# The values' bias added where the attention's outputs are split, loads and chunks spread, and integers written by ScalarE

## The edit

1. The bias of the values is added to the transposed attention outputs as they are split into two parts (ScalarE by a bias of its activation, VectorE by one more operand). The products with Wo, their sums, the matmul that spreads the row and its copy go; the output's bias is loaded to all partitions by a broadcasting load.
2. The bias additions to x by GpSimd, the maxima and the rounding of the weights are put at other steps; the first two no longer wait for the outputs.
3. ScalarE scales Wk and Wv itself as it writes their high parts. GpSimd keeps the low part of Wk (scaling, then subtraction), VectorE takes that of Wv in one operation.
4. The loads of the feed-forward weights are cut in halves and put at steps 5 to 13.
5. For h, and for the first three groups of x, ScalarE writes the scaled values as 16-bit integers into the place of the result, and VectorE clips both sides in one operation, in place.

```diff
-        WT_STEPS = {27: (0,), 29: (1,), 31: (2, 3)}
+        WT_STEPS = {26: (0,), 28: (1,), 30: (2,), 31: (3,)}
...
-        WS_STEPS = {-2: 2, 0: 3}
...
-        BO_STEP, CLIP_STEP = 8, 8
+        CLIP_STEP = 8
...
-        XB_STEPS = {9: (0, 0), 10: (0, 1), 13: (1, 0), 14: (1, 1), 20: (2, 0), 21: (2, 1), 22: (3, 0), 25: (3, 1)}
-        PAD_STEP, WSCALE_STEP = 12, 23
-        WMAX_STEPS = {14: (0, 0, 3), 15: (0, 3, 6), 16: (1, 0, 3), 17: (1, 3, 6), 22: (2, 0, 2)}
-        ROUND_STEPS = {24: (0, 0, 3), 25: (0, 3, 6), 26: (1, 0, 3), 27: (1, 3, 6), 28: (2, 0, 1), 29: (2, 1, 2)}
+        XB_STEPS = {5: (0, 0), 7: (0, 1), 8: (1, 0), 13: (1, 1), 18: (2, 0), 20: (2, 1), 21: (3, 0), 25: (3, 1)}
+        PAD_STEP, WSCALE_STEP = 12, 22
+        WMAX_STEPS = {14: (0, 0, 3), 15: (0, 3, 6), 16: (1, 0, 3), 17: (1, 3, 6), 19: (2, 0, 2)}
+        ROUND_STEPS = {23: (0, 0, 3), 24: (0, 3, 6), 25: (1, 0, 3), 26: (1, 3, 6), 27: (2, 0, 1), 28: (2, 1, 2)}
+        LOAD_STEPS = {5: (0, 0), 6: (0, 1), 7: (1, 0), 9: (1, 1), 10: (2, 0), 13: (2, 1)}
...
# GpSimd
-            def weights_scaled(c):
...
-            def value_bias(quarter):
...
-            def value_bias_sum(quarter):
...
-            def weights_low(c):
...
+            def wk_low(c):
+
                 cols = slice(c * WC, (c + 1) * WC)
+                pool.wait_ge(w_hi, 3 * c + 1)
+                pool.wait_ge(wk_lo, c)
+                nc.gpsimd.tensor_scalar(Wstage["Wk"][:, :, cols], Wstage["Wk"][:, :, cols], WSCALE, 0.0,
+                                        ALU.mult, ALU.add).then_inc(wk_scaled, 1)
+                pool.wait_ge(wk_scaled, c)
+                nc.gpsimd.tensor_tensor(W16["Wk"][1][:, :, cols], Wstage["Wk"][:, :, cols], W16["Wk"][0][:, :, cols],
+                                        ALU.subtract).then_inc(wk_lo, 1)
...
# ScalarE
-            act.dma_start(bo_row[:, :], bo.rearrange("(a n) -> a n", a=1)).then_inc(bo_in, 16)
+            act.dma_start(bo_all[:, :], bo.rearrange("(a n) -> a n", a=1).broadcast_to((P, DM))).then_inc(bo_in, 16)
...
-                        act.wait_ge(w_scaled, 2 * c + i - 1)
+                        act.wait_ge(w_in[c], 48)
...
-                nc.scalar.activation(oT[0][:, n % SLOTS, :], turned_view(n)[:, :], ACT.Copy).then_inc(ot_hi, 1)
+                nc.scalar.activation(oT[0][:, n % SLOTS, :], turned_view(n)[:, :], ACT.Identity,
+                                     bias=bv_sb[:, n % SLOTS:n % SLOTS + 1]).then_inc(ot_hi, 1)
...
-                nc.scalar.activation(half_chunk(h, g), half_chunk(h, g), ACT.Copy, bias=ROUND, scale=scales[:, 3:4]).then_inc(hr_done, 1)
+                nc.scalar.activation(half_chunk(hq, g).bitcast(i16), half_chunk(h, g), ACT.Copy, scale=scales[:, 3:4]).then_inc(hr_done, 1)
...
# VectorE
-                nc.vector.tensor_tensor(oT[1][:, n % SLOTS, :], turned_view(n)[:, :], oT[0][:, n % SLOTS, :],
-                                        ALU.subtract).then_inc(ot_lo, 1)
+                nc.vector.scalar_tensor_tensor(out=oT[1][:, n % SLOTS, :], in0=turned_view(n)[:, :],
+                                               scalar=bv_sb[:, n % SLOTS:n % SLOTS + 1], in1=oT[0][:, n % SLOTS, :],
+                                               op0=ALU.add, op1=ALU.subtract).then_inc(ot_lo, 1)
...
+                if (g - 1) in W_STEPS:
+                    weight_low(W_STEPS[g - 1], "Wv", 2, wv_lo)
...
+            def clipped(dst, done):
+
+                nc.vector.tensor_scalar(dst, dst.bitcast(i16), QMAX, -QMAX - 1.0, ALU.min, ALU.max).then_inc(done, 1)
...
-                integers(half_chunk(hq, g), half_chunk(h, g), hc_done, g + 1, hq_done, between=g - 2 if g >= 2 else None)
+                clipped(half_chunk(hq, g), hq_done)
+                if g >= 2:
+                    output(g - 2)
```

More of the change, by code:

```diff
@@ L60, in build @@
 def build(nc, x, ctx_in, Wq, bq, Wk, bk, Wv, bv, Wo, bo, clip_x, clip_down, w_gate, w_up, w_down, out):
-    f32, f16, bf16 = mybir.dt.float32, mybir.dt.float16, mybir.dt.bfloat16
+    f32, f16, bf16, i16 = mybir.dt.float32, mybir.dt.float16, mybir.dt.bfloat16, mybir.dt.int16
     ALU, ACT, X = mybir.AluOpType, mybir.ActivationFunctionType, mybir.AxisListType.X
@@ L83, in build @@
         bv_sb = sb("bv_sb", [P, SLOTS], f32)
-        bo_row = sb("bo_row", [1, DM], f32)
         bo_all = sb("bo_all", [P, DM], f32)
@@ L115, in build @@
         Wo16 = [sb(f"Wo_{part}", [P, SLOTS, DM], f16, attn) for part in ("hi", "lo")]
-        bv_wo = sb("bv_wo", [P, 2, 2, DM], f32, attn)
-        diag = bv_wo[:, 0, 0, :].rearrange("p (i c) -> p i c", i=KT)
+        spare = sb("spare", [P, 2, 2, DM], f32, attn)
+        diag = spare[:, 0, 0, :].rearrange("p (i c) -> p i c", i=KT)
         xh = sb("xh", [P, TP, DM], f32, attn)
@@ L139, in build @@
         w_int = {n: sb(f"{n}_int", [P, IT * DM], bf16, late)[:, :] for n in ("gate", "up")}
-        w_int["down"] = bv_wo[:, :, :, :].rearrange("p a i c -> p (a i c)")[:, DM:].bitcast(bf16)
+        w_int["down"] = spare[:, :, :, :].rearrange("p a i c -> p (a i c)")[:, DM:].bitcast(bf16)
         late.close()
@@ L174, in build @@
         x_in = [sem(f"x_in{p}") for p in range(PAIRS)]
-        ctx_in_s, bias_in, bo_in, clip_in, wo_in, ffn_w_in = sem("ctx_in_s"), sem("bias_in"), sem("bo_in"), sem("clip_in"), sem("wo_in"), sem("ffn_w_in")
+        ctx_in_s, bias_in, bo_in, clip_in, wo_in, ffn_w_in, wd_in = (
+            sem("ctx_in_s"), sem("bias_in"), sem("bo_in"), sem("clip_in"), sem("wo_in"), sem("ffn_w_in"), sem("wd_in"))
         w_in = [sem(f"w_in{c}") for c in range(WCHUNKS)]
         w_first = {n: sem(f"{n}_first") for n in ("Wq", "Wk", "Wv")}
-        bv_times, bo_chain = sem("bv_times"), sem("bo_chain")
         stored = sem("stored")
         ident_done, consts_done = sem("ident_done"), sem("consts_done")
-        w_scaled, w_hi, wq_lo, wkv_lo, wo_hi, wo_lo = sem("w_scaled"), sem("w_hi"), sem("wq_lo"), sem("wkv_lo"), sem("wo_hi"), sem("wo_lo")
-        bias_cols, bias_scaled, clip_exp_done, bo_summed, bo_psum, bo_done = sem("bias_cols"), sem("bias_scaled"), sem("clip_exp_done"), sem("bo_summed"), sem("bo_psum"), sem("bo_done")
+        wk_scaled, w_hi, wq_lo, wk_lo, wv_lo, wo_hi, wo_lo = (
+            sem("wk_scaled"), sem("w_hi"), sem("wq_lo"), sem("wk_lo"), sem("wv_lo"), sem("wo_hi"), sem("wo_lo"))
+        bias_cols, bias_scaled, clip_exp_done = sem("bias_cols"), sem("bias_scaled"), sem("clip_exp_done")
         stats_done, rstd_done, ln_done, xb_done = (
@@ L215, in build @@
         xr_done, xr_late, xq_done, xqT_psum, xqT_done = sem("xr_done"), sem("xr_late"), sem("xq_done"), sem("xqT_psum"), sem("xqT_done")
-        gate_done, up_done, sil_done, h_done, hr_done, hc_done, hq_done = (
-            sem("gate_done"), sem("up_done"), sem("sil_done"), sem("h_done"), sem("hr_done"), sem("hc_done"), sem("hq_done"))
+        gate_done, up_done, sil_done, h_done, hr_done, hq_done = (
+            sem("gate_done"), sem("up_done"), sem("sil_done"), sem("h_done"), sem("hr_done"), sem("hq_done"))
         down_done, y_done, res_done, res_late = sem("down_done"), sem("y_done"), sem("res_done"), sem("res_late")
@@ L350, in late_load @@
                     sp.dma_start(x_sb[:, p * TP:(p + 1) * TP, :], x_v[:, p * TP:(p + 1) * TP, :]).then_inc(x_in[p], 16)
[L351 to L357, removed]
+                if g in LOAD_STEPS:
+                    which, half = LOAD_STEPS[g]
+                    if which == 2:
+                        sp.dma_start(wd_f[:, half, 0:I], w_down[half * P:(half + 1) * P, :]).then_inc(wd_in, 16)
+                    else:
+                        dst, w = ((wg_f, w_gate), (wu_f, w_up))[which]
+                        t0, t1 = ((0, 3), (3, IT - 1))[half]
+                        sp.dma_start(dst[:, t0:t1, :], w[t0 * P:t1 * P, :].rearrange("(t p) n -> p t n", p=P)).then_inc(ffn_w_in, 16)
+                        if half:
+                            sp.dma_start(dst[0:ILAST, IT - 1, :], w[(IT - 1) * P:I, :]).then_inc(ffn_w_in, 16)
             def turn_probabilities(n, hd):
@@ L468, in add_bias @@
                 if pair == 0:
-                    pool.wait_ge(bo_done, 1)
-                    pool.wait_ge(out_added, 2 * i + 2)
-                elif i == 0:
+                    pool.wait_ge(bo_in, 16)
+                    pool.wait_ge(ln_done, 1)
+                else:
                     pool.wait_ge(ln_pool, 2 * pair)
@@ L508, in _ @@
             pool.dma_start(clips[:, 1:2], clip_down.rearrange("(a n) -> a n", a=1)).then_inc(clip_in, 16)
-            weights_scaled(1)
             def split(n, hd):
@@ L532, in step @@
                 if g in W_STEPS:
[L533 to L551, removed]
+                    wk_low(W_STEPS[g])
                 if g in LN1_STEPS:
@@ L624, in weights_hi @@
                     else:
-                        act.wait_ge(w_scaled, 2 * c + i - 1)
+                        act.wait_ge(w_in[c], 48)
                     nc.scalar.activation(W16[n][0][:, :, cols], Wstage[n][:, :, cols], ACT.Copy,
```

(36 more changed lines are left out.)

## The program it belongs to

```python
def attention(q, k, v):                      # k = v = context, q = layernorm(x)
    qh, kh, vh = q @ Wq + bq, k @ Wk + bk, v @ Wv + bv     # split into 16 heads of 64
    scores = where(causal, -inf, einsum('bnhd,bmhd->bhnm', qh, kh))
    att = softmax(scores / sqrt(64))
    return einsum('bhnm,bmhd->bnhd', att, vh) @ Wo + bo

def act_quant(x, clip):                      # one scale for the whole tensor
    scale = sigmoid(clip) * max(abs(x)) / 127
    return clip_to(round(x / scale), -128, 127) * scale

x = x + attention(layernorm(x), ctx, ctx)
xq = act_quant(layernorm(x), clip_x)
h = act_quant(silu(xq @ wq(w_gate).T) * (xq @ wq(w_up).T), clip_down)
out = x + h @ wq(w_down).T                   # wq: the same integers with one scale per row
```

## Baseline

| | before |
|---|---|
| median of 3 runs | 313.65 us |
| profiled execution: time | 315.54 us |
| its span | 313.7 us |
| TensorE matmul busy | 267.0 us (85%) |
| VectorE busy | 238.9 us (76%) |
| GpSimd busy | 214.1 us (68%) |
| ScalarE busy | 198.3 us (63%) |
| chain that ended last | PE 43%, POOL 21%, DVE 17%, DMA 6%, issue 5%, ACT 5% |

### Its profile

The page is one execution under the profiler, slowest core; times in us unless marked ns, Lnnn a source line. Parts: engine busy times, 40 slices in busy tenths (PEclk is TensorE's granted clock), DMA queues, the critical chain, the costliest instruction groups (busy, mean ns, idle before and its releaser), DMA issues.

```text
span 313.7 us, 7989 instructions
## 1 busy us (share of the span) xinstructions
PE 267.0 (85%) x3010; PEld 193.6 (62%) x3014; DVE 238.9 (76%) x477; ACT 198.3 (63%) x539; POOL 214.1 (68%) x267
## 2 busy tenths in 40 slices
PE   5888987389679999889999999999999589896642
PEld 4656655358548878668788778887786243343431
DVE  3768779537937788498788799788858638996996
ACT  3578888427526777286786667788722359985900
POOL 3569999938938996677779788986762416560352
PEclk9999999959959999999999999999999769999998
DMA  7936946956913599337568747458780000000123
GB/s 244 359 112 135 153 101 143 218 109 144 208 33 69 70 137 169 69 74 100 101 99 115 151 80 97 69 88 123 115 170 0 0 0 3 0 0 1 42 94 134
DMA packets 93236, 32.38 MB, mean 103 GB/s; under 512 B 82357, under 2 KB 92942, under 8 KB 93198
## 3 DMA queue, kind: packets, MB, share of 16 engines
q1 hardware_dynamic: 93084, 31.86, 52.3%
q10 hardware_dynamic: 50, 0.01, 0.0%
q0 software_dynamic: 64, 0.00, 0.0%
HBM read 9.45 MB, written 2.10 MB: 37 GB/s over the span
## 4 chain that ended last, share of the span: by engine, by line
PE 43%; POOL 21%; DVE 17%; DMA 6%; issue 5%; ACT 5%; SPq 1%; POOLq 0%; DVEq 0%; ACTq 0%
PE bank L1104 24%; POOL prob L522 8%; POOL prob L519 5%; PE bank L1160 4%; PE pv L1104 4%; DVE hq L1042 4%; DMA xT<-x 3%; PE bank L1337 3%; PE bank L1209 3%; DVE y L1084 2%; DVE peaks L1061 2%; ACT prob L654 2%; DMA probT<-prob 1%; PE bank L1151 1%; PE pv L1127 1%
## 5 line engine op out<-in xcount | busy, mean ns | idle before, releaser
L522 POOL TENSOR_TENSOR prob<-prob 128x480 f16<-128x480 f32 x64 | 70.6, 1104 | 5.3
L654 ACT ACTIVATE prob<-bank,exp_bias 128x120 f32<-128x120 f32 x256 | 71.5, 362 | 2.1
L519 POOL TENSOR_SCALAR prob<-prob 128x480 f16<-128x480 f32 x64 | 39.3, 614 | 32.8 <-ACT prob L654 32.3
L851 DVE TENSOR_REDUCE bank<-bank 128x4 f32<-128x480 f32 x64 | 39.2, 658 | 20.9 <-PE bank L1160 20.7
L1104 PE MATMUL bank<-xT,Wq_hi 128*128 128x512 f16 x128 | 40.1, 397 | 7.5 <-DMA xT<-x 6.6
L1104 PE MATMUL bank<-Wo_hi,oT_hi 128*128 128x256 f16 x128 | 35.4, 276 | 1.0 <-DVE x_sb L894 0.9
L1104 PE MATMUL bank<-Wo_lo,oT_hi 128*128 128x256 f16 x128 | 35.3, 276 | 0.0
L1104 PE MATMUL bank<-Wo_hi,oT_lo 128*128 128x256 f16 x128 | 35.2, 275 | 0.0
L1104 PEld LDWEIGHTS pv<-v_hi,probT 120*128 120x128 f16 x512 | 27.4, 99 | 4.5 <-DMA probT<-prob 0.7
L669 ACT ACTIVATE k_hi<-bank,bk_sb 128x240 f16<-128x240 f32 x32 | 14.9, 465 | 24.2 <-PE bank L1104 24.2
L1104 PE MATMUL pv<-v_hi,probT 120*128 120x65 f16 x512 | 29.7, 195 | 0.5 <-DMA probT<-prob 0.3
(11 more groups left out here) (173 smaller groups left out, 742.8 us busy)
## 6 DMA issues: line engine op xcount, KB each, us to landing
x_sb<-in_x SPq DMA_DIRECT2D x4, 512.0 KB, 3.7
out<-y SPq DMA_DIRECT2D x8, 256.0 KB, 2.1
Wk_stage<-in_L_xattn_Wk SPq DMA_DIRECT2D x4, 256.0 KB, 5.9
Wv_stage<-in_L_xattn_Wv SPq DMA_DIRECT2D x4, 256.0 KB, 6.0
Wq_stage<-in_L_xattn_Wq SPq DMA_DIRECT2D x4, 256.0 KB, 6.2
Wo_f<-in_L_xattn_Wo SPq DMA_DIRECT2D x1, 1024.0 KB, 8.8
probT<-prob SPq DMA_TRANSPOSE x64, 3.2
ctx_sb<-in_ctx SPq DMA_DIRECT2D x4, 240.0 KB, 3.7
```

Of the source, the lines that this page charges most:

```text
L519: nc.gpsimd.tensor_scalar(prob16[:, ring, hd, 0, :, 0:SK], prob[:, ring, hd], 1.0, 0.0, ALU.mult, ALU.add).then_inc(split_hi[hd], 1)
L522: nc.gpsimd.tensor_tensor(prob16[:, ring, hd, 1, :, 0:SK], prob[:, ring, hd], prob16[:, ring, hd, 0, :, 0:SK], ALU.subtract).then_inc(spli ...
L654: last = nc.scalar.activation(prob[:, ring, hd, u], S_bank[hd][:, u * SK:(u + 1) * SK], ACT.Exp, bias=exp_bias[:, ring, hd, u:u + 1], scal ...
L851: nc.vector.tensor_reduce(S_bank[hd][:, 4 * SK:4 * SK + 4], S_bank[hd][:, 0:4 * SK].rearrange("p (u k) -> p u k", u=4), X, ALU.max).then_i ...
```

## Timing with the edit

Change in run time: -6.2%.

The kernel after takes 293.49 us (median of 4 runs, 293.28 to 295.57) against 314.46 us for the kernel before (4 runs, 311.76 to 316.69). The ratio is 0.9375, 95% interval 0.9291 to 0.9458: about 21 us, or 6%, faster. The profiled executions are 293.28 us (span 291.5) and 315.54 us (span 313.7).

The account below looks back on a forecast made before the run. The prediction took VectorE to bound the closing down projection and a chain of waits mostly through GpSimd to bound 20 to 88 us. Savings of 8, 7, 1.5 and 0.5 us sum to 17 us, giving 297 us, range 290 to 304.

Parts of the forecast that it names:

- The closing stage: Closing down projection: one 16-bit clip replaces VectorE's two operations, ScalarE sets the pace at 1.56 us per half chunk; 8 us saved.
- The early stretch: Between 20 and 88 us: net about 8 us of work leave GpSimd, part of it slack; 7 us counted.
- The crowded steps: Near 122 to 175 us: bias additions and loads moved out of crowded steps give some 1.5 us.
- The integers of x: Quantising x: 0.5 us gained, most being hidden under the warming matmuls.
- The forecast's rival: Integer clip stays 1.62 us; GpSimd's slack swallows most early gain, its bias addition delaying transposes: 309 us; within 2%, chance 0.08.

## Afterwards

### Why the range held, though the early gain came another way

The main cause of the 21 us is that four waits were shortened. VectorE's two float clips in the closing stage became one of integers: with them put back the kernel took 7.3 us more. TensorE no longer waits 4.1 us for the bias row that GpSimd summed, to start behind it at 1.2 GHz: with that part alone the attention was 6 us shorter in the trace. VectorE no longer waits for a bias addition that it doesn't yet need: with that wait and the old places of the additions put back the kernel took 3.3 us more. And a weight load no longer goes out ahead of a transfer that TensorE waits for: with the old loads put back the kernel took 2.9 us more. These make 19.5 us of 21; as they come from medians and a trace, and from two chips, the sum is an estimate. What is left is of the size of TensorE's clock: in the profiled executions the stage between the two scales was 2.6 us shorter after, at a granted clock of 0.96 and not 0.88. The new shares of the work on Wk and Wv, and the new places of the maxima and the rounding of the weights, have no kernel of their own.

**The closing stage: forecast 8 us, measured 7.4 in the traces.** The reasoning held: VectorE, with two clips per half chunk, set the pace before, and with one clip ScalarE's 1.56 us does. The sizes were a little off: the clip takes 0.83 us on average, not 0.55, as four of the eight last about 1 to 1.5 us beside GpSimd's sums; the last sums run beside GpSimd's too, so that the run-out behind ScalarE is 5.7 us on VectorE, not 4.5; and ScalarE's eight operations overlap a little and last 11.8 us together, not the 12.5 us of eight times 1.56.

**The early stretch: forecast 7 us because some 8 us of work leave GpSimd. This step failed, and that its size was near is luck.** A slot is two heads of a pair of batches; its gap is the time since VectorE wrote the low part of the queries of the slot before. The traces gain 9.7 us in slots 8 to 11. Of these, 3.1 us at slot 8 belong to the loads, told below, and little of the other 6.6 us is GpSimd's time. Up to slot 7 the gaps gained 0.2 us, although the scaling of Wv and its low parts had left GpSimd there; a kernel with the old arrangement of these weights and only the bias moved reached slot 7 0.26 us later than the kernel after. The chain of waits had named GpSimd in these slots, but less work on it gained next to nothing there. With the old products computed again by GpSimd, and nobody waiting for them, the trace lost 1.2 us from slot 7 to slot 11, 0.9 us of it in slot 11; with the values' bias moved to the split and nothing else changed, slot 11's gap fell from 13.2 to 6.6 us. The cost of the bias row was mainly the place where TensorE waited for it, in front of the next scores, and not the engine time. The forecast had those rows in view as GpSimd's busy time and did not ask which instruction of TensorE stood behind them. In the medians, the products without the wait cost 4.1 us; between about 1 us and that, the share of GpSimd's time is open.

**The crowded steps: forecast 1.5 us near 122 to 175 us for bias additions and loads together. Measured 3.4 us at slot 17 (126 to 136 us before) and 3.1 us at slot 8 (55 to 69 us).** For the bias additions the place was right, but not the reason, crowded steps alone. With the second pair's two additions at their old steps and each output tile waiting for its own half alone, the kernel took 292.58 us, no more than the changed kernel's 293.49; with the old wait as well, 296.80 us, VectorE idle for 4.08 us ahead of its first tile of that pair. It was the wait of one line of VectorE's code for more than that line needs, for an addition that GpSimd reached late at the old step. Whether the earlier steps would have ended the stall without the finer wait was not run; in the changed kernel the later addition ends 3.6 us before that tile. For the loads the forecast had the right suspicion in the wrong place: of the whole loads the one that mattered was the first, at step 4 of the loop, which delayed the second pair's x and so slot 8. With the loads put back the kernel took 296.36 us and slot 8's gap was 14.2 us instead of 11.1; the other slots' gaps changed by less than 1 us.

**The integers of x: forecast 0.5 us, no gain measured.** From the scale of x to that of h, floats took 35.60 us at a granted clock of 0.95; integers took 35.49 us at 0.96, and 35.70 us at 0.95 in two other kernels. The gain stayed hidden, as the forecast said of most of it.

**What the forecast left out is TensorE's clock behind the scale of x.** The profiled execution of the kernel before had 0.88 over that stage, and took 2.6 us longer there. That this belongs to the kernel before, and not to some of its executions, isn't shown: over its executions the mean clock of the whole kernel ranged from 0.953 to 0.978, and the changed kernel with its loads put back, the same in this stage, took 36.87 us there at 0.91.

The forecast's rival, that GpSimd's earlier additions delay the next pair's transposes, did not come true: slot 8, which begins the second pair, has a gap 3.1 us shorter, and those of slots 16 and 24, which begin the third and the fourth, went from 6.10 to 6.22 and from 6.82 to 7.02 us.

### What to carry to other kernels

Where an engine waits in order for a side result, ask first what stands behind that wait in its own queue: taking the wait away, or making it wait for no more than its instruction uses, was worth 3 to 6 us here, while work taken off the engine that the chain of waits named brought 0.2 us in the first eight slots, where no such wait hung on it. A load that nobody needs soon should not be issued just ahead of a transfer that the next stage waits for. And where two engines alternate over a tensor, an operation removed from the slower one is worth the difference of their paces and no more: here ScalarE's 1.56 us per half chunk became the floor.

### What the hardware showed that was not expected

**VectorE's clips last longer while GpSimd's sums run.** In the kernel after, the first three clips, with GpSimd idle, take 0.56 us; the fourth takes 1.52 us. Timelines of VectorE and of GpSimd, kernel after:

```profile
275.87 0.56 DVE L1013 TENSOR_SCALAR hq<-hq 128x1536 bf16<-128x1536 int16 x1 [0.91 <-ACT hq L740]
...
277.34 1.52 DVE L1013 TENSOR_SCALAR hq<-hq 128x1536 bf16<-128x1536 int16 x1 [0.25 <-ACT hq L740]
```

```profile
277.17 1.27 POOL L567 TENSOR_TENSOR y<-y,x_sb 128x512 f32<-128x512 f32 x1 [10.30 <-DVE y L1052]
```

GpSimd's sum began first and ended at 278.44 us; the clip began at 277.34 and ended 0.42 us after that sum. In the kernel before, the float clip took 0.96 us with GpSimd idle and 2.02 to 2.03 us beside a sum, three and five times; the 1.62 us that the forecast took as its price are the mean of both. So 1.62 us was never the price of the operation alone, and of its 13.0 us in that stage some 5.3 us, five times the difference, went with GpSimd's sums. The Trainium skill, page "SBUF — State Buffer", section "Who interferes with whom", says that VectorE in its two-port modes and GpSimd exclude each other for the length of an instruction, the one that issues later standing still. These timelines agree: of the clip's 1.52 us, 1.10 lie beside the sum that began first.

**A clip of 16-bit integers costs what one of bfloat16 costs:** 0.56 us for 128x1536 with GpSimd idle, in both; in float32 the like operation took 0.96 us. The Trainium skill, page "VectorE: DVE Perf Modes", section "What auto-detection actually checks", puts an operation with a single source, source and destination in SBUF and shapes that fit, into a faster mode still where every tensor is 16-bit too; the trace agrees for int16 to bfloat16, with 0.56 against 0.96 us. ScalarE gained nothing by the narrower output: 1562 ns against 1563.
